# Zero products get a second place, a strip of the output bank, and the engines' order tables are laid anew, in an eight-core audio tower kernel

## The chip, the cores and the metric

One Trainium2 chip, all 8 cores (two dies of four). Each core does 8 of the 64 sequences, as 4 pairs; no core speaks to another. The metric is the device time of the slowest core in microseconds (us). Engines are called by their names in the profile: PE is TensorE (matmuls), PEld its weight loads, DVE VectorE, ACT ScalarE, POOL GpSimd, SP SyncE.

## What is computed

The reference is one tower of five blocks on x of 64 x 375 x 64 (sequences, time, features), cut here to what matters:

```
h = tok(x)                        # 4 dense layers with tanh, then a strided convolution: 375 -> 188 tokens
h = h + attn0(layernorm(h))       # 32 heads of width 2, causal, softmax
h = h + moe(layernorm(h))         # 16 experts, the best 2 per token, layernorm at the end
h = h + attn1(layernorm(h))       # 8 heads of width 8; each query keeps its 56 largest scores (30% of 188)
h = h + ffn(layernorm(h))         # two-layer ffn with gelu, for the 93 best-scored tokens of a sequence only
```

The zero products of this case belong to none of these: they multiply a zeroed tile by itself, and nobody reads what they leave.

## The kernel before, in words

The work of a core is cut into named steps, and each engine walks a table of such names, written out by hand (strings of tokens `step:pair.part`): `PE_ORDER`, `ACT_ORDER`, `POOL_ORDER`, `DVE_ORDER`. Engines meet only by semaphores; each runs its table in order, so a step that waits holds up all behind it.

The steps, by PE's names (lines are those of the profile):

- `tok:i.k`: the first block for pair i. `rows:i.f`: heads of attention 0 laid out by transposes (L740).
- `a:i.0` to `a:i.17`: attention 0 of pair i in 16 steps and two to drain. A step masks and computes scores into one of two double banks (L763, L772), and multiplies the exponentials of two steps ago by the values, into the output bank `ps_y` (L791, L795). Pair 0's second half goes to `ps_v`.
- `y0T`, `yn0T`, `proj0`, `hn1T`, `gate`, `gT` :n: the chain from attention 0 to the experts' gates, with DVE and ACT between them.
- `x:n.0` to `x:n.17`: the 16 experts. Step e computes expert e's first product and its gate rows (L880, L881); each odd step from 3 on adds the second products of two experts into `ps_y` (L897). POOL multiplies between them (L1614), ACT copies (L1352, L1354). n = 0 and 1 are the two sequences of pair 0 apart (188 columns), n = 2, 3, 4 are pairs 1, 2, 3 (376 columns).
- `moeT`, `hn2T`, `qk1`, `fheads` or `heads`: the chain to attention 1. `score:i.k`: its scores, in 8 chunks. `v1` its values.
- `val:i.0` to `val:i.16`: per chunk, two transposes of the kept exponentials (L1063 to L1065), a copy by ACT after each (L1452), and the products with the values (L1077).
- `y1T`, `yn1T`, `proj1`, `h3T`, `route`, `ffz0`, `ffz1`, `ffo`, `ffT`: the rest of a pair. `spread` (L1130, L1134) lays out the router's scores for DVE.
- `idle:b.m`: m zero products of 256 columns in bf16 into score bank b (`stand_in`, L1164). They can stand only where the score banks are free, thus not within attention 0 or the experts.

DVE does the normalisations and above all the selection (`topk`, L2033 and L2038): 32 chunks of 39 picks (a MAX8 or MATCH_REPLACE8 each), 1,248 in all, 312 for each pair. `max:i.k` (L2021) is the first maximum of a chunk. Picks have no place of their own: at each of 309 points of DVE's program `fill()` takes as many picks as the next entry of the selection table `FILLS` says, and `rest:0` at the end would take what is left. `lk:0` is the last chunk's subtraction (L2047). `ba:i` starts with L1880 on `ps_u`, `yn:n` with L1880 on `ps_vx` (from n = 2 on) or `ps_u`; `ch:i.k` (L2090 to L2113) are the twelve operations which rank the tokens of pair i and choose among them; the last is followed by the store of that pair.

Per pair, the order of dependence is: `tok`, `rows`, `a`, gates, `x`, `qk1`, scores, first maximum, exponentials (ACT), 39 picks per chunk (DVE), exponentials of what was not kept (ACT), a subtraction (POOL), `val`, back chain. Pair i + 1 runs its first three blocks while DVE selects for pair i; `yn:3` is pair 2's step between the attention 0 and its experts, and comes on DVE behind the 312th pick.

Of the kernel before, what the change touches and what calls it, by code (L numbers as in the profile page):

```python
# [21 lines left out]
P = 128  # L22
# [202 lines left out]
score:0.5 idle:3.11 score:0.6 idle:3.13 score:0.7 rows:2.0 idle:3.13 y0T:2 rows:2.1 idle:3.15 yn0T:2 idle:3.5 proj0:2
rows:2.2 rows:2.3 idle:3.6 rows:2.4 idle:3.32 hn1T:2 rows:2.5 rows:2.6 gate:2 idle:3.53 rows:2.7 idle:3.3 gT:2
idle:3.6 tok:3.0 x:2.0 v0:2 x:2.1 tok:3.1 x:2.2 x:2.3 val:0.0 tok:3.2 x:2.4 x:2.5 tok:3.3 x:2.6 x:2.7 tok:3.4 val:0.1
x:2.8 x:2.9 x:2.10 tok:3.5 x:2.11 x:2.12 x:2.13 tok:3.12 x:2.14 x:2.15 tok:3.13 a:2.0 x:2.17 a:2.1 a:2.2 v1:0 a:2.3
moeT:2 val:0.2 val:0.3 a:2.4 val:0.4 a:2.5 a:2.6 val:0.5 val:0.6 a:2.7 a:2.8 hn2T:2 a:2.9 qk1:2 a:2.10 val:0.7 a:2.11
a:2.12 val:0.8 a:2.13 val:0.9 a:2.14 val:0.10 a:2.15 val:0.11 val:0.12 a:2.16 a:2.17 idle:3.3 heads:1 y0T:3 score:1.0  # L230
yn0T:3 val:0.13 proj0:3 score:1.1 rows:3.0 score:1.2 val:0.14 rows:3.1 score:1.3 hn1T:3 val:0.15 rows:3.2 gate:3
val:0.16 rows:3.3 score:1.4 rows:3.4 score:1.5 y1T:0 rows:3.5 score:1.6 rows:3.6 yn1T:0 score:1.7 proj1:0 scored:1
idle:1.4 gT:3 idle:1.34 rows:3.7 x:3.0 x:3.1 v0:3 x:3.2 h3T:0 x:3.3 route:0 x:3.4 ffz0:0 x:3.5 x:3.6 x:3.7 x:3.8
ffz1:0 x:3.9 x:3.10 ffo:0 v1:1 x:3.11 x:3.12 x:3.13 ffT:0 x:3.14 x:3.15 a:3.0 val:1.0 a:3.1 x:3.17 a:3.2 a:3.3 moeT:3
val:1.1 a:3.4 val:1.2 val:1.3 a:3.5 a:3.6 val:1.4 a:3.7 a:3.8 val:1.5 a:3.9 hn2T:3 a:3.10 qk1:3 a:3.11 val:1.6 a:3.12
val:1.7 a:3.13 a:3.14 a:3.15 a:3.16 a:3.17 val:1.8 idle:3.37 y0T:4 idle:3.13 heads:2 score:2.0 val:1.9 score:2.1
yn0T:4 proj0:4 score:2.2 val:1.10 score:2.3 hn1T:4 gate:4 score:2.4 val:1.11 score:2.5 score:2.6 val:1.12 val:1.13
score:2.7 scored:2 idle:1.9 val:1.14 idle:1.4 val:1.15 idle:1.20 val:1.16 idle:1.3 gT:4 y1T:1 idle:1.6 yn1T:1 x:4.0
x:4.1 x:4.2 proj1:1 x:4.3 x:4.4 x:4.5 h3T:1 x:4.6 x:4.7 x:4.8 v1:2 route:1 x:4.9 x:4.10 x:4.11 x:4.12 ffz0:1 x:4.13
ffz1:1 x:4.14 x:4.15 x:4.17 ffo:1 moeT:4 idle:3.1 ffT:1 idle:3.22 val:2.0 idle:3.42 val:2.1 idle:3.7 val:2.2 hn2T:4  # L240
idle:3.7 qk1:4 val:2.3 idle:3.8 val:2.4 idle:3.25 val:2.5 idle:3.7 val:2.6 idle:3.61 val:2.7 heads:3 score:3.0
score:3.1 score:3.2 val:2.8 val:2.9 val:2.10 val:2.11 score:3.3 val:2.12 val:2.13 score:3.4 score:3.5 val:2.14
val:2.15 val:2.16 y1T:2 yn1T:2 score:3.6 proj1:2 h3T:2 route:2 ffz0:2 score:3.7 ffz1:2 scored:3 idle:1.74 ffo:2
idle:1.6 ffT:2 idle:1.6 val:3.0 idle:1.92 val:3.1 v1:3 spread:0 val:3.2 val:3.3 val:3.4 val:3.5 val:3.6 val:3.7
val:3.8 val:3.9 val:3.10 val:3.11 val:3.12 val:3.13 spread:1 val:3.14 val:3.15 val:3.16 y1T:3 yn1T:3 proj1:3 spread:2
h3T:3 route:3 ffz0:3 spread:3 ffz1:3 ffo:3 ffT:3
# [87 lines left out]
def audio_tower(nc, dram, out):  # L334
    with ExitStack() as ctx:
# [287 lines left out]
        def _(pe):  # L623
# [1587 lines left out]
```

## Time and profile before

| | us |
|---|---|
| time, median of 3 runs | 663.12 |
| lowest and highest run | 658.19, 663.19 |
| time of the profiled execution | 658.39 |
| its span on the slowest core (core 6) | 656.9 |
| spans of the other cores | 648.2 to 656.3 |
| PE busy, DVE busy, ACT busy, POOL busy on core 6 | 533.5, 516.4, 433.5, 162.6 |

The profiled execution's time is its slowest span and 1.5 us around it. Busy times are sums over the whole span; which engine holds up the end differs from stage to stage. "PEclk" is the clock that the chip grants TensorE, as a share of 2.4 GHz: 0.50 is 1.2 GHz and 1.00 is 2.4 GHz, and nothing between occurs but by averaging over a window.

### The profile page before, as it was taken

What the parts mean: (1) busy time and instruction counts of PE and PEld (TensorE: products, weight loads), DVE (VectorE), ACT (ScalarE), POOL (GpSimd) and SP (SyncE); (2) the same over time, 40 slices, a digit from 0 to 9 for tenths busy, and PEclk for the clock granted to TensorE, in tenths of its full rate; (3) what the DMA queues carried; (4) which work ended last, traced back from release to release, by engine and by line L of the source; (5) the groups of instructions that cost most, each with busy time, mean ns of one, the idle gap of its engine ahead of it and who ended that gap; (6) DMA issues with size and microseconds to landing.
All of it is one profiled execution on the core that took longest, in us unless ns stands there. A gap on an engine that the chain in (4) does not pass through costs nothing.

```text
span 656.9 us, 16434 instructions; the slowest of 8 cores (648.2 to 656.9 us)
## 1 busy us (share of the span) xinstructions
PE 533.5 (81%) x4563; PEld 339.1 (52%) x4563; DVE 516.4 (79%) x2506; ACT 433.5 (66%) x1196; POOL 162.6 (25%) x196
## 2 busy tenths in 40 slices
PE   5798889888998988987889997687789685945765
PEld 3675455554577445465543556453267442833542
DVE  5461323255979999908999999999999999999955
ACT  3367886679785988698779877657845754632331
POOL 7010043330211381142045214105604200211100
PEclk9899886889799999785599999589989655975555
DMA  6000000000000000000000000000000000000000
GB/s 206 27 2 2 1 3 0 1 2 2 3 1 2 2 1 2 2 2 2 1 0 2 2 2 2 1 1 2 0 1 2 1 0 2 1 0 1 1 7 18
DMA packets 1765, 5.23 MB, mean 8 GB/s; under 512 B 162, under 2 KB 1038, under 8 KB 1548
## 3 DMA queue, kind: packets, MB, share of 16 engines
q1 hardware_dynamic: 1676, 4.18, 2.0%
q8 instruction: 38, 0.62, 0.4%
q14 instruction: 51, 0.42, 0.2%
HBM read 3.80 MB, written 0.39 MB: 6 GB/s over the span
## 4 chain that ended last, share of the span: by engine, by line
PE 35%; DVE 27%; issue 22%; ACT 12%; POOL 1%; DMA 1%; DVEq 1%; ACTq 0%; SPq 0%; POOLq 0%
DVE w_s L2038 10%; DVE m L2033 7%; PE ps_s L1164 5%; PE ps_s L763 3%; PE ps_vx L1077 3%; PE ps_y L791 2%; PE ps_s L880 2%; PE ps_s L772 2%; DVE m L2021 2%; PE ps_u L1063 2%; ACT pt L1452 1%; ACT squared L1512 1%; PE ps_y L897 1%; PE ps_vx L686 1%; PE ps_u L1065 1%
## 5 line engine op out<-in xcount | busy, mean ns | idle before, releaser
L2038 DVE MATCH_REPLACE8 w_s<-m,w_s 128x188 f32<-128x188 f32 x672 | 219.9, 334 | 0.0
L2033 DVE MAX8 m<-w_s 128x8 f32<-128x188 f32 x576 | 168.3, 338 | 0.7 <-issue 0.5
L1164 PE MATMUL ps_s<-still 128*128 128x256 bf16 x854 | 108.8, 285 | 0.4 <-ACT w_s L1422 0.4
L1164 PEld LDWEIGHTS ps_s<-still 128*128 128x128 bf16 x854 | 86.0, 103 | 17.6 <-issue 4.1
L1614 POOL TENSOR_TENSOR hp<-hrg 128x376 f32<-128x376 f32 (+1 forms) x80 | 65.5, 830 | 113.7 <-ACT hrg L1354 99.6
L1619 POOL TENSOR_TENSOR e_s<-e_s,w_s 128x564 f32<-128x564 f32 x31 | 42.7, 1381 | 131.3 <-ACT w_s L1444 109.4
L880 PE MATMUL ps_s<-hn1T,pack_up 128*128 128x376 f32 (+1 forms) x160 | 63.2, 483 | 5.2 <-ACT hrg L1354 5.1
L1316 ACT ACTIVATE e<-ps_s 128x752 f32<-128x752 f32 x64 | 51.3, 801 | 10.9 <-PE ps_y L795 9.4
L1452 ACT COPY pt<-ps_u 128x380 f32<-128x380 f32 x64 | 30.0, 468 | 42.6 <-PE ps_u L1065 42.3
L1352 ACT ACTIVATE hrg<-ps_s,pack_down 128x376 f32<-128x376 f32 (+1 forms) x80 | 41.3, 517 | 18.9 <-PE ps_s L881 18.3
L1077 PE MATMUL ps_vx<-pt,vp 128*32 128x188 f32 (+2 forms) x384 | 38.7, 357 | 17.2 <-ACT pt L1452 17.1
L2038 DVE MATCH_VALUE_LOAD w_s<-m,w_s 128x8 f32 x672 | 50.4, 75 | 2.0 <-ACT e_s L1432 2.0
L763 PE MATMUL ps_s<-hidden_keys,ident_b 128*128 128x496 bf16 x128 | 41.6, 410 | 5.9 <-ACT e L1317 4.5
L1077 PEld LDWEIGHTS ps_vx<-pt,vp 128*32 128x32 f32 x384 | 31.2, 143 | 25.8 <-issue 23.6
L1444 ACT ACTIVATE w_s<-w_s,nmax 128x188 f32<-128x188 f32 x93 | 35.0, 445 | 13.7 <-DVE w_s L2038 13.6
L880 PEld LDWEIGHTS ps_s<-hn1T,pack_up 128*128 128x128 f32 x160 | 27.9, 211 | 26.2 <-issue 24.5
L1432 ACT ACTIVATE e_s<-w_s,nmax 128x188 f32<-128x188 f32 x96 | 36.3, 441 | 3.9
L1063 PE MATMUL ps_u<-pack_tok,e_s 128*128 128x128 f32 x64 | 23.5, 366 | 17.6 <-ACT pt L1452 15.8
L897 PE MATMUL ps_y<-hp,pack_down 128*64 128x376 f32 (+1 forms) x160 | 31.2, 469 | 7.5 <-POOL hp L1614 7.3
L772 PEld LDWEIGHTS ps_s<-qT,kT 15*128 15x128 bf16 x512 | 19.1, 97 | 30.3 <-issue 30.1
L791 PE MATMUL ps_y<-e,vp 128*32 128x188 f32 x448 | 31.5, 357 | 1.8 <-ACT e L1317 1.7
L1354 ACT COPY hrg<-ps_s 128x376 f32<-128x376 f32 (+1 forms) x80 | 32.6, 408 | 0.0
(379 smaller groups left out, 991.2 us busy)
## 6 DMA issues: line engine op xcount, KB each, us to landing
pack_up<-in_up SPq DMA_DIRECT2D x1, 1160.5 KB, 11.5
x_in<-in_x SPq DMA_DIRECT2D x4, 187.5 KB
pack_attn<-in_attn SPq DMA_DIRECT2D x1, 602.5 KB, 8.7
pack_down<-in_down SPq DMA_DIRECT2D x1, 585.5 KB, 12.6
out<-x_in SPq DMA_DIRECT2D x4, 94.0 KB
pack_tok<-in_tok SPq DMA_DIRECT2D x1, 322.0 KB, 4.9
pack_taps<-in_taps SPq DMA_DIRECT2D x1, 275.4 KB
hsum<-in_rows SPq DMA_DIRECT2D x1, 2.5 KB
```

Source lines behind the costliest of these rows:

```text
L763: pe.matmul(ps_s[n % 2][:, b, 0:2 * UNIT], ident_b[:], hidden_keys[:].unsqueeze(1).broadcast_to([P, 2, UNIT]), start=True, stop=False, ski ...
L791: pe.matmul(o[32 * c:32 * c + 32, T * u:T * u + T], vp0[0][:, u, w], e0[:, n % 2, c, 0:T], start=(m == 0), stop=False, skip_group_check=True)
L880: pe.matmul(bank(e % 2)[:, c], w1e[:, e, :], hn1T_room[:, c], start=True, stop=True)
L897: pe.matmul(ps_y[r:r + D, c], w2e[:, e, :], hp[:, e % RING, c], start=(e == 1), stop=(e >= E - 2), skip_group_check=True).then_inc(*pe_f.s ...
L1077: last = pe.matmul(ps_v[32 * g:32 * g + 32, T * u + n0:T * u + n1], vp1[m][:, u, 32 * h:32 * h + 32], pt[m][:, at:at + n1 - n0], start=(j ...
L1164: pe.matmul(bank(b)[:, 0:STAND_IN], still[:, 0:P], still[:], start=True, stop=True)
L1316: act.activation(dst[:, :, :, 0:T], src[:, :, :, 0:T], ACT.Exp)
L1352: act.activation(hr[:, e % RING, c], bank(e % 2)[:, c], ACT.Relu, bias=b1e[:, e:e + 1])\
L1614: pool.tensor_tensor(hp[:, e % RING, c], hr[:, e % RING, c], hg[:, e % RING, c], ALU.mult).then_inc(*pool_f.step(f"hp{e}"))
L1619: pool.tensor_tensor(e_s[:, k], e_s[:, k], w_s[:, k], ALU.subtract).then_inc(*pool_t.step(f"kept{k}"))
L2033: dve.max(m8[:, k, t, :], w_s[:, k, t, :]).then_inc(*dve_t.step(f"k{k}r{r}m{t}"))
L2038: dve.match_replace(w_s[:, k, t, :], m8[:, k, t, :], w_s[:, k, t, :], NEG)\
```

## The change

It adds a second kind of zero product. It multiplies 128 columns of the zeroed tile and adds the result into columns 384 to 511 of the output bank `ps_y`, which attentions and experts leave alone (they use columns 0 to 375); it starts no new sum (`start=False`), so it clears nothing of the sums beside it. `busy:0.m` in `PE_ORDER` is m of them.

```
+            def stand_by(_, many):
+
+
+                for _ in range(many):
+                    pe.matmul(ps_y[:, 3 * P:4 * P], still[:, 0:P], still[:, 0:P], start=False, stop=False, skip_group_check=True)
...
-                      "score": scores1, "val": values1, "idle": stand_in, "ffz0": lambda i, _: back_ffz(i, 0), "ffz1": lambda i, _: back_ffz(i, 1)}
+                      "score": scores1, "val": values1, "idle": stand_in, "busy": stand_by, "ffz0": lambda i, _: back_ffz(i, 0), "ffz1": lambda i, _: back_ffz(i, 1)}
```

All four order tables and `FILLS` are new. One line of `PE_ORDER` after, from the experts of pair 0's first sequence:

```
+tok:2.5 x:0.2 yn0T:1 x:0.3 proj0:1 x:0.4 x:0.5 x:0.6 busy:0.2 rows:1.0 busy:0.25 x:0.7 x:0.8 x:0.9 x:0.10 rows:1.1
```

No other step of the reference's work is added, dropped or changed in shape. Counted in the tables: before, `idle` stands at 47 places with 854 products and `busy` at none; after, `idle` at 59 places with 874, and `busy` at 50 places with 700. By stage, from PE's tables:

| stretch of PE's table | idle before | idle after | busy after |
|---|---|---|---|
| start to `y0T:3` | 366 | 327 | 306 |
| `y0T:3` to `heads:3` | 310 | 194 | 394 |
| `heads:3` to `val:3.0` | 86 | 0 | 0 |
| `val:3.0` to `y1T:3` | 92 | 285 | 0 |
| `y1T:3` to the end | 0 | 68 | 0 |

The names in the rows below are those of the tiles; lines after L211 stand 4 higher in the changed kernel, and L1174 is the new product. PE in the middle of the experts of pair 0's first sequence (L880, L881, L897 an expert's products; L740 a transpose of pair 1's heads), before:

```order
L880 MATMUL ps_s<-hn1T,pack_up 128x188
L881 MATMUL ps_s<-gT,pick 128x188
L897 MATMUL ps_y<-hp,pack_down 64x188 x2
L880 MATMUL ps_s<-hn1T,pack_up 128x188
L881 MATMUL ps_s<-gT,pick 128x188
L740 MATMUL ps_vx<-ident_b,zq 128x94 x8
L880 MATMUL ps_s<-hn1T,pack_up 128x188
```

The same place after:

```order
L901 MATMUL ps_y<-hp,pack_down 64x188 x2
L884 MATMUL ps_s<-hn1T,pack_up 128x188
L885 MATMUL ps_s<-gT,pick 128x188
L1174 MATMUL ps_y<-still 128x128 x2
L744 MATMUL ps_vx<-ident_b,zq 128x94 x8
L1174 MATMUL ps_y<-still 128x128 x25
L884 MATMUL ps_s<-hn1T,pack_up 128x188
```

The products stand in the same order, with 27 zero products around the transposes. PE after the last chunk's values (L1077) to the end of pair 3, before:

```order
L1077 MATMUL ps_vx<-pt,vp 32x60
L1015 MATMUL ps_u<-pack_tok,y 94x128 x4
L1099 MATMUL ps_vx<-hsum,ones 94x256
L1002 MATMUL ps_u<-pack_tok,yn 128x94 x2
L1111 MATMUL ps_vx<-pack_attn,x_room 94x128 x2
L1130 MATMUL ps_s<-x_in,ones 94x376
L1134 MATMUL ps_s<-ones,x_in 94x1 x4
L1009 MATMUL ps_u<-pack_tok,hn 64x94 x4
L1123 MATMUL ps_u<-x,pack_up 1x376
L1141 MATMUL ps_vx<-x,pack_up 128x376
```

The same stretch after:

```order
L1168 MATMUL ps_s<-still 128x256 x6
L1019 MATMUL ps_u<-pack_tok,y 94x128 x4
L1103 MATMUL ps_vx<-hsum,ones 94x256
L1168 MATMUL ps_s<-still 128x256 x10
L1006 MATMUL ps_u<-pack_tok,yn 128x94 x2
L1168 MATMUL ps_s<-still 128x256 x6
L1115 MATMUL ps_vx<-pack_attn,x_room 94x128 x2
L1168 MATMUL ps_s<-still 128x256 x45
L1013 MATMUL ps_u<-pack_tok,hn 64x94 x4
L1168 MATMUL ps_s<-still 128x256 x7
L1127 MATMUL ps_u<-x,pack_up 1x376
```

Here zero products of the old kind stand between the steps of the chain, 68 from the first to the last of them, and `spread:2` (L1130, L1134) has moved to before the last chunks. On DVE the counts of picks before two marks stay: 312 before `yn:3` and 936 after it, in both kernels. Between `lk:0` and `ba:3` DVE now has 16 ranking operations instead of 13, as `ch:0.0` and two of pair 1 moved there.

## Rows read from the trace of the kernel before

**Rows 1.** Cores: span and mean granted TensorE clock.

```profile
core 1: 648.2 us, clock 0.837
...
core 6: 656.9 us, clock 0.817
```

**Rows 2.** The page's 40 slices of the span, core 6, three of its lines.

```profile
PE   5798889888998988987889997687789685945765
...
DVE  5461323255979999908999999999999999999955
...
PEclk9899886889799999785599999589989655975555
```

**Rows 3.** Windows, core 6: busy us (x instructions) of each engine, then clock.

```profile
0.00:158.20 158.20, 132.11 (x1267) 85.61 (x1267) 60.49 (x196) 107.30 (x302) 41.56 (x69) 0.89 0.08 26
158.20:293.80 135.60, 123.27 (x1263) 77.35 (x1257) 115.55 (x577) 108.04 (x285) 39.51 (x45) 0.90 0.01 2
293.80:622.90 329.10, 256.55 (x1955) 163.90 (x1956) 321.03 (x1644) 210.03 (x589) 81.57 (x82) 0.78 0.01 2
622.90:656.90 34.00, 21.55 (x86) 12.22 (x85) 19.35 (x91) 8.19 (x24) 0.00 (x0) 0.50 0.04 12
```

**Rows 4.** DVE's timeline at `yn:3`, and the last subtraction, `ba:3`, last multiplication.

```profile
293.82 0.95 DVE L1880 RECIPROCAL rec<-ps_vx 94x128 f32<-94x128 f32 x1 [14.69 <-PE ps_vx L1015]
...
622.91 1.04 DVE L2047 TENSOR_TENSOR e_s<-e_s,w_s 128x188 f32<-128x188 f32 x3
...
631.21 0.35 DVE L1880 RECIPROCAL rec<-ps_u 94x32 f32<-94x32 f32 x1 [2.50 <-PE ps_u L1015]
...
639.48 0.42 DVE L2069 TENSOR_TENSOR hsum<-h,hn 94x256 f32<-94x256 f32 x1
...
651.89 0.42 DVE L2109 TENSOR_TENSOR x_in<-ps_u,taken 94x256 f32<-94x256 f32 x1 [1.86 <-PE ps_u L1157]
```

**Rows 5.** Windows of the half clock before `yn:3` (8 windows), their sum; PE before it.

```profile
27.30:30.70 3.40, 3.40 (x14) 2.24 (x15) 0.00 (x0) 1.34 (x3) 0.23 (x1) 0.53 0.00 0
...
95.70:109.40 13.70, 13.63 (x66) 8.72 (x63) 3.56 (x19) 10.02 (x42) 4.76 (x8) 0.51 0.01 2
...
269.80:283.40 13.60, 13.60 (x115) 7.38 (x118) 8.47 (x40) 9.01 (x22) 3.88 (x3) 0.51 0.01 2
sum 61.30, PE 60.99 PEld 34.95 DVE 30.06 ACT 40.20 POOL 14.62; mean PE 7.62 PEld 4.37 DVE 3.76 ACT 5.03 POOL 1.83
...
27.30:293.10 265.80, 238.29 (x2412) 150.64 (x2413) 160.63 (x737) 206.12 (x562) 67.66 (x93) 0.88 0.01 2
```

**Rows 6.** PE's timeline: the same products at half and at full clock.

```profile
101.09 0.83 PE L740 MATMUL ps_vx<-ident_b,zk 94*128 94x94 bf16 x8
102.77 0.89 PE L897 MATMUL ps_y<-hp,pack_down 128*64 128x188 f32 x4
...
119.16 0.50 PE L740 MATMUL ps_vx<-ident_b,zq 94*128 94x94 bf16 x8
...
120.83 0.54 PE L897 MATMUL ps_y<-hp,pack_down 128*64 128x188 f32 x4
...
267.07 0.58 PE L763 MATMUL ps_s<-hidden_keys,ident_b 128*128 128x496 bf16 x2
...
271.89 1.03 PE L763 MATMUL ps_s<-hidden_keys,ident_b 128*128 128x496 bf16 x2
```

**Rows 7.** The zero products of before: one stretch of PE's timeline, their weight loads.

```profile
568.29 10.21 PE L1164 MATMUL ps_s<-still 128*128 128x256 bf16 x92
...
L1164 PEld LDWEIGHTS ps_s<-still 128*128 128x128 bf16 x854 | 86.0, 103 | 17.6 <-issue 4.1
```

**Rows 8.** Windows with many zero products, 176 to 210, and without them, the end.

```profile
176.00:210.00 34.00, 30.81 (x329) 25.09 (x329) 30.28 (x155) 25.45 (x69) 6.23 (x9) 1.00 0.01 2
...
583.80:656.90 73.10, 42.37 (x200) 25.82 (x200) 58.45 (x296) 18.60 (x49) 4.82 (x4) 0.50 0.02 6
```

**Rows 9.** Windows, core 6: from the residual sum to the last multiplication.

```profile
639.48:651.89 12.41, 10.08 (x30) 4.61 (x30) 8.46 (x43) 2.94 (x7) 0.00 (x0) 0.50 0.05 16
```

More of the change, by code:

```diff
@@ L225 @@
[L225 to L244, printed above, removed]
@@ L245 @@
-val:3.8 val:3.9 val:3.10 val:3.11 val:3.12 val:3.13 spread:1 val:3.14 val:3.15 val:3.16 y1T:3 yn1T:3 proj1:3 spread:2
-h3T:3 route:3 ffz0:3 spread:3 ffz1:3 ffo:3 ffT:3
+tok:0.0 idle:3.8 tok:0.1 idle:3.11 tok:0.2 idle:3.16 tok:0.3 idle:3.3 wc:0.0 tok:0.4 idle:3.9 tok:0.5 idle:3.10 wc:0.1
+idle:3.27 tok:0.12 idle:3.6 tok:0.13 idle:3.13 tok:1.0 v0:0 idle:3.1 tok:1.1 idle:3.22 tok:1.2 idle:3.18 tok:1.3
+idle:3.11 tok:1.4 rows:0.0 rows:0.1 rows:0.2 idle:3.3 rows:0.3 rows:0.4 tok:1.5 rows:0.5 a:0.0 a:0.1 rows:0.6 a:0.2
@@ new lines @@
+a:2.15 val:0.10 a:2.16 a:2.17 heads:1 val:0.11 y0T:3 score:1.0 yn0T:3 val:0.12 proj0:3 score:1.1 val:0.13 hn1T:3
+rows:3.0 score:1.2 score:1.3 val:0.14 gate:3 rows:3.1 val:0.15 score:1.4 rows:3.2 val:0.16 rows:3.3 score:1.5
+score:1.6 rows:3.4 rows:3.5 score:1.7 y1T:0 yn1T:0 gT:3 rows:3.6 proj1:0 x:3.0 rows:3.7 x:3.1 v1:1 v0:3 x:3.2 h3T:0
+x:3.3 x:3.4 busy:0.9 x:3.5 route:0 x:3.6 x:3.7 ffz0:0 x:3.8 ffz1:0 busy:0.24 ffo:0 x:3.9 x:3.10 x:3.11 x:3.12 x:3.13
+busy:0.24 x:3.14 x:3.15 a:3.0 a:3.1 x:3.17 ffT:0 a:3.2 moeT:3 val:1.0 a:3.3 busy:0.4 a:3.4 val:1.1 busy:0.51 val:1.2
@@ new lines @@
+a:3.5 busy:0.28 hn2T:3 a:3.6 val:1.3 a:3.7 busy:0.10 val:1.4 a:3.8 val:1.5 qk1:3 a:3.9 a:3.10 a:3.11 val:1.6 busy:0.31
+a:3.12 a:3.13 busy:0.1 a:3.14 busy:0.17 a:3.15 val:1.7 a:3.16 busy:0.11 a:3.17 idle:3.6 y0T:4 idle:3.4 heads:2 yn0T:4
+val:1.8 score:2.0 score:2.1 val:1.9 val:1.10 proj0:4 score:2.2 val:1.11 score:2.3 score:2.4 val:1.12 val:1.13 hn1T:4
+gate:4 val:1.14 score:2.5 score:2.6 score:2.7 gT:4 x:4.0 x:4.1 x:4.2 val:1.15 val:1.16 x:4.3 y1T:1 busy:0.15 yn1T:1
+busy:0.11 proj1:1 v1:2 x:4.4 x:4.5 x:4.6 busy:0.38 h3T:1 busy:0.14 route:1 ffz0:1 x:4.7 x:4.8 busy:0.3 ffz1:1 x:4.9
@@ new lines @@
+busy:0.34 ffo:1 x:4.10 busy:0.27 x:4.11 x:4.12 x:4.13 x:4.14 ffT:1 x:4.15 busy:0.42 x:4.17 moeT:4 val:2.0 idle:3.38
+val:2.1 idle:3.44 val:2.2 hn2T:4 idle:3.5 val:2.3 qk1:4 idle:3.43 val:2.4 idle:3.7 val:2.5 idle:3.7 val:2.6 idle:3.7
+val:2.7 idle:3.22 val:2.8 idle:3.7 val:2.9 idle:3.4 heads:3 val:2.10 val:2.11 score:3.0 score:3.1 val:2.12 score:3.2
+val:2.13 val:2.14 score:3.3 score:3.4 val:2.15 val:2.16 y1T:2 yn1T:2 score:3.5 proj1:2 h3T:2 route:2 score:3.6 ffz0:2
+ffz1:2 ffo:2 score:3.7 ffT:2 val:3.0 v1:3 spread:0 val:3.1 spread:1 idle:3.34 val:3.2 idle:3.7 val:3.3 idle:3.12
@@ L247 @@
+val:3.4 idle:3.7 val:3.5 idle:3.7 val:3.6 idle:3.7 val:3.7 idle:3.118 val:3.8 idle:3.7 val:3.9 idle:3.7 val:3.10
+idle:3.7 val:3.11 spread:2 idle:3.38 val:3.12 idle:3.7 val:3.13 idle:3.7 val:3.14 idle:3.7 val:3.15 idle:3.7 val:3.16
+idle:3.6 y1T:3 idle:3.10 yn1T:3 idle:3.6 proj1:3 idle:3.45 h3T:3 idle:3.7 route:3 ffz0:3 spread:3 ffz1:3 ffo:3 ffT:3
 """
 ACT_ORDER = """
-tok:0.0 tok:0.1 tok:0.2 tok:0.3 tok:0.4 tok:0.5 ra:0 tok:0.12 tok:0.13 wc:0.0 rb:0 keys0:0.0 tok:1.0 keys0:0.1 tok:1.1
-v0:0 tok:1.2 keys0:0.2 rows:0.0 tok:1.3 wc:0.1 rows:0.2 rows:0.4 tok:1.4 a:0.0 a:0.1 rows:0.6 tok:1.5 a:0.2 a:0.3 ra:1
```

118 lines of the change are left out of this document (62 added, 56 removed), and 12 rows, old and new, of the table FILLS.

## The prediction, before the result was known

> **What bounds the kernel now.** I read the views in this order: cores, the 40 slices, windows by stage, DVE's timeline at its longest waits, then PE's timeline at both clocks. The cores run the same program in 648.2 to 656.9 us, and the faster has the higher mean clock [rows 1]: the clock decides something. The slices show how [rows 2]. DVE is at most half busy in most of the first ten slices, near 90% or more from there on but for one slice, and half busy in the last two. PE is at 70 to 90% almost everywhere, while its clock goes back and forth, and is at half in all of the last four slices.
>
> The windows give four stages [rows 3]. Until 158.2 there is nothing to pick: DVE works 60 of 158 us and waits for the chain through PE, ACT and POOL. From 158.2 to 293.8 DVE takes the 312 picks of pair 0; it has none left at 279.13 and waits 14.69 us for PE's y0T:3, which opens yn:3 [rows 4]. From 293.8 to 622.9 DVE works 321.0 of 329.1 us: it alone is the bound, and what PE does there is hidden. From 622.9, after the last subtraction, a chain of PE, ACT and DVE runs down for 34 us.
>
> So there are three terms: when PE reaches y0T:3 (every us earlier is a us earlier for 936 picks, down to the 14.69 us that DVE waits there, and further as DVE's picks begin earlier too); what DVE's bound stretch loses in waits, now 329.1 - 321.0 = 8.1 us; and the last 34 us.
>
> **Term 1: the way to y0T:3.** Before it lie eight windows at half clock, 61.3 us with 60.99 us of PE work in them, so PE has no wait left there [rows 5]. The same products at either clock: eight transposes 0.83 and 0.50 us, an expert pair's second products 0.89 and 0.54, an attention step's mask 1.03 and 0.58 [rows 6]. At full clock they take 0.60, 0.61 and 0.56 of the time, so about 0.41 goes: 61 x 0.41 = 25 us. That is what half clock costs PE before y0T:3.
>
> What fell ahead of the drops is work with gaps in it: experts and attentions, where no zero products could stand. Where many of them stood, from 176 to 210, the clock stayed at 1.00 [rows 8]. Zeros thus hold it, and I expect 700 more of them in experts and attentions to hold most of it. I take four fifths of the 25 us, 20, with bounds 0 (the half clock stays) and 25.
>
> The price is 306 new products before y0T:3. The trace has none of 128 columns; the nearest rows are the transposes, bf16 from a load of the array each and 94 columns: 0.50 / 8 = 0.0625 us at full and 0.83 / 8 = 0.104 at half clock [rows 6]. From above there is the old product of 256 columns, 10.21 / 92 = 0.111 us [rows 7]. 306 x 0.0625 = 19 us; bounds 0 (all in waits) and 306 x 0.111 = 34. From 27.3 to 293.1 PE is idle 265.8 - 238.3 = 27.5 us [rows 5], in waits of 0.3 to 1.5 us for ACT and DVE which zero products may fill, and at full clock these waits grow. I let half of the 19 us lie on the path: 9.5. The change in the old kind, 366 to 327, lies in waits and counts nothing. Term 1 is 9.5 - 20 = -10.5 us. Does DVE allow it? Its wait of 14.69 us covers it, even if its first picks came no earlier.
>
> On one point the skill speaks against this. The row of the zero products' weight loads has 103 ns for 128 columns [rows 7]. The Trainium skill (TensorE: Matmul & The Clock Gate, section LDWEIGHTS) says a load takes its columns divided by 1.2 GHz, 107 ns for 128, whatever follows. The trace agrees with that duration, but the transposes come every 62 ns, each with a load of its own, so loads overlap there; by the rule the sum would be that of the first rival below.
>
> **Term 2: the bound stretch.** The picks, 936, and all other DVE work stay the same; one ranking operation leaves it. PE idles 329.1 - 256.6 = 72.5 us in it [rows 3], and 394 new products cost 25 us, fewer old ones give back 116 x 0.111 = 13 before heads:3. That is hidden behind the picks. The 193 more old products after val:3.0 lie where PE waits for kept chunks: it works 42 of 73 us at half clock [rows 8]. The stalls of 8.1 us can shrink to 0, or grow where picks, laid anew, meet exponentials that are not ready. I take 0, bounds -6 and +6.
>
> **Term 3: the last 34 us.** It runs wholly at half clock [rows 3]. Now 68 zero products stand in it, and 285 before it. From the last subtraction to ba:3 it takes 631.21 - 622.91 = 8.3 us [rows 4]. PE's part shrinks by 3, but 16 ranking operations come first instead of 13: 0.96 for the subtraction and about 6 for them, 7.0; -1.3 us. From ba:3 to hsum the chain is mostly DVE and ACT: yn1T and proj1 give 0.6. From hsum, 639.48, to the last multiplication, 651.89, are 12.4 us [rows 4], in which PE works 10.1 us and DVE 8.5 [rows 9]; 0.41 of PE's is 4.1. That would leave 8.3, but DVE's own ranking, with the short waits between its steps and less the two operations that moved ahead, needs about 8.9: -3.5. Term 3 is -5.4 us; bounds 0 (half clock stays) and -7.5 (DVE's ranking hides better). The 68 products take 68 x 0.111 = 7.5 us, in waits for ACT and DVE of at least that length; at half clock they would overrun by about 3.
>
> **The sum.** -10.5 + 0 - 5.4 = -15.9 us. Against the profiled execution's 658.39 us that is 642.5. That execution lies 4.7 us below the median of the runs, 663.12, and near their lowest. A steadier clock should narrow this spread; I add a fifth of it, as an estimate, and forecast 643.5 us, 3.0% under the median. Worst and best of the bounds add to 0 + 34 + 6 + 3 and to -25 - 6 - 7.5 = -38.5; neither end is likely, as the costs and the gains hang on the same clock.
>
> **The rivals.**
> 1. *The new products cost as much as the old, 0.107 us.* For it speaks the load's row of 103 ns [rows 7]; against it the transposes' pace [rows 6]. Then 306 cost 33 us; 27.5 us of waits take up half of that, 16 are on the path, and term 1 is -4. The sum is -9.4: 649 to 650 us.
> 2. *PE is not what y0T:3 waits for.* ACT works 206 of 266 us before it [rows 5], with many short steps in a fixed order, and POOL's gains sit in the chain to heads. If ACT's order sets y0T:3, a faster PE only waits longer: term 1 is -2 and term 3 stays, 651 to 656 us. Against it: at half clock PE has no gap at all (60.99 of 61.3).
> 3. *The clock falls all the same, and the zero products are then only ballast: slower.* The place is the experts and attentions before y0T:3, at 0.104 us each [rows 6]: 306 x 0.104 = 32 us, half of it on the path, +16. With the end as well at half clock, +3, it is 677; with the end at full clock 658.4 + 16 - 5.4 = 669. It decides as soon as what fillers put on the path exceeds what the clock gives back, at a share regained under two fifths (0.4 x 25 = 10 against 9.5). For it: at 98 us PE was busy without a gap and still had 1.2 GHz [rows 5]. Against it: 176 to 210 [rows 8].
> 4. *The new orders trip DVE in its bound stretch.* The selection table takes picks at other points; if exponentials of pair 1 to 3 come late once or twice, 5 to 10 us go, and the sum is -6 to -11: 648 to 653.
>
> **How the numbers follow.** My forecast's own case (634 to 648 us) has 0.50; rival 1 has 0.12, rival 2 0.15, rival 3 0.11, rival 4 0.12. This kernel's measurement tells about 1% from no change, 6.6 us: faster means under 656.5, slower over 669.7. Faster are the forecast, rivals 1 and 4, and a good part of 2: 0.78. Within 1% are the rest of 2 and a mild form of 3: 0.14. Slower is the rest of 3: 0.08. The range is 632 to 660 us: it holds the forecast, rivals 1, 2 and 4, and leaves out rival 3 and a gain of over 31 us.
>
> **What would show it.** In the changed kernel's profile: the new products at about 60 ns each and 700 in number; windows at half clock before y0T:3 of 15 us or less, against 61; yn:3 on DVE at 279 to 288 us instead of 293.8, with a wait ahead of it of 5 to 14 us; from there to the last subtraction still 323 to 335 us; full clock in the last 34 us, and these down to 28 or 29; the cores' spans within 5 us. Wrong would be: yn:3 at 292 or later with a full clock (rival 2) or with a half one (rival 3), products at 100 ns (rival 1), or over 335 us from yn:3 to the last subtraction (rival 4).

## The result, and the profile after

The changed kernel takes 630.56 us, the median of 4 runs (630.28 to 634.0), against 661.7 us (658.19 to 663.19) for four runs of the kernel before. The ratio is 0.955, 95% interval 0.949 to 0.960. The forecast was 643.5 us and its range 632 to 660: the direction was right, and the gain, 31 us, was larger than the range allowed: the time lies 1.4 us under its low end. The profiled execution takes 630.28 us with a span of 628.7, 28.2 us less than the span before.

Cores of the changed kernel (answers to [rows 1]): slowest and fastest lie 4.2 us apart, against 8.7.

```profile
core 0: 628.7 us, clock 0.887
...
core 5: 624.5 us, clock 0.897
```

Three lines of its 40 slices (answers to [rows 2]). The clock is now full in most of the first 17 slices. In the middle, where DVE alone is the bound, it still falls; in the last slices it is full until shortly before the end.

```profile
PE   5899898999999999958899996689999560699995
...
DVE  5471424347999999789997999999999999999986
...
PEclk9999989899999999976799999589999655569997
```

Its windows by stage (answers to [rows 3]): before the first pick, to `yn:3`, to the last subtraction, to the end.

```profile
0.00:146.70 146.70, 129.41 (x1412) 88.95 (x1412) 61.52 (x199) 107.29 (x303) 41.37 (x69) 0.97 0.09 28
146.70:267.95 121.25, 115.59 (x1366) 75.76 (x1364) 114.89 (x574) 105.36 (x279) 39.80 (x45) 1.00 0.01 2
267.95:600.12 332.17, 272.04 (x2359) 180.93 (x2359) 323.67 (x1642) 209.09 (x591) 82.01 (x82) 0.82 0.01 2
600.12:628.70 28.58, 20.26 (x152) 13.93 (x149) 19.53 (x93) 8.17 (x24) 0.00 (x0) 0.84 0.05 15
```

DVE's marks (answers to [rows 4]), and its longest wait in the bound stretch, at a place where the kernel before waits 0.58 us. The wait ahead of `yn:3` is down from 14.69 to 4.77 us: 9.9 of the 25.9 us came out of it, and the other 16 from picks that began, and were done, earlier (at 263.2 us instead of 279.1).

```profile
267.95 0.95 DVE L1890 RECIPROCAL rec<-ps_vx 94x128 f32<-94x128 f32 x1 [4.77 <-PE ps_vx L1019]
...
341.47 0.42 DVE L1983 TENSOR_TENSOR yn<-hn,ps_vx 94x256 f32<-94x256 f32 x1 [4.08 <-PE ps_vx L929]
...
600.12 1.04 DVE L2057 TENSOR_TENSOR e_s<-e_s,w_s 128x188 f32<-128x188 f32 x3
...
606.87 0.35 DVE L1890 RECIPROCAL rec<-ps_u 94x32 f32<-94x32 f32 x1
...
614.48 0.42 DVE L2079 TENSOR_TENSOR hsum<-h,hn 94x256 f32<-94x256 f32 x1
...
623.67 0.42 DVE L2119 TENSOR_TENSOR x_in<-ps_u,taken 94x256 f32<-94x256 f32 x1 [0.17 <-DVE taken L2110]
```

All of the half clock before `yn:3` (answers to [rows 5]): two windows, 10.3 us, where there were eight with 61.3.

```profile
76.90:83.80 6.90, 6.36 (x47) 4.11 (x47) 2.16 (x13) 6.63 (x14) 1.14 (x2) 0.51 0.01 1
121.30:124.70 3.40, 3.40 (x11) 1.92 (x12) 1.48 (x5) 1.87 (x8) 1.32 (x3) 0.50 0.00 0
```

Twenty-five new products in PE's timeline (answers to [rows 7]): 1.56 us, 0.062 each, at full clock.

```profile
91.28 1.56 PE L1174 MATMUL ps_y<-still 128*128 128x128 bf16 x25
```

The group of their weight loads: one lasts 99 ns, longer than load and product take together in a row of them.

```profile
L1174 PEld LDWEIGHTS ps_y<-still 128*128 128x128 bf16 x700 | 40.9, 99 | 8.5 <-issue 6.2
```

By the terms of the prediction, on the slowest core of each profile:

| term | predicted | measured |
|---|---|---|
| 1: start of `yn:3` (293.82 to 267.95) | -10.5 | -25.9 |
| 2: from there to the last subtraction (329.1 to 332.2) | 0 | +3.1 |
| 3: from there to the end (34.0 to 28.6) | -5.4 | -5.4 |
| sum | -15.9 | -28.2 |

So one term failed, and by much. The experiments ask why.

### The profile page after: what moved, and what is told of

It is laid out like the page before. It is cut to its first block, busy times and chain, and to the rows that moved or that the text cites. A ratio compares the mean times of both kernels' runs of the same rounds, so it can differ in the third digit from the quotient of the medians.

```text
span 628.7 us, 17869 instructions; the slowest of 8 cores (624.5 to 628.7 us)
## 1 busy us (share of the span) xinstructions
PE 537.3 (85%) x5283; PEld 359.6 (57%) x5283; DVE 519.6 (83%) x2506; ACT 429.9 (68%) x1194; POOL 163.2 (26%) x196
## 4 chain that ended last, share of the span: by engine, by line
DVE 37%; issue 26%; PE 23%; ACT 11%; DVEq 1%; DMA 1%; POOL 1%; ACTq 0%; SPq 0%; POOLq 0%
DVE w_s L2048 13%; DVE m L2043 9%; PE ps_s L884 3%; DVE m L2031 3%; PE ps_y L1174 2%; PE ps_y L901 2%; PE ps_s L767 2%; PE ps_y L795 2%; PE ps_s L776 1%; DVE hrg L2100 1%; ACT squared L1522 1%; ACT w_s L1454 1%; DVE hrg L2103 1%; PE ps_vx L1081 1%; DMA pack_tok<-in_tok 1%
## 5 line engine op out<-in xcount | busy, mean ns | idle before, releaser
L1174 PE MATMUL ps_y<-still 128*128 128x128 bf16 x700 | 48.1, 221 | 0.0
L1174 PEld LDWEIGHTS ps_y<-still 128*128 128x128 bf16 x700 | 40.9, 99 | 8.5 <-issue 6.2
L767 PE MATMUL ps_s<-hidden_keys,ident_b 128*128 128x496 bf16 x128 | 37.4, 374 | 2.0 <-ACT e L1327 1.9
L1081 PE MATMUL ps_vx<-pt,vp 128*32 128x188 f32 (+2 forms) x384 | 31.2, 304 | 5.7 <-ACT pt L1462 5.5
L776 PEld LDWEIGHTS ps_s<-qT,kT 15*128 15x128 bf16 x512 | 17.7, 92 | 26.3 <-issue 26.3
L1081 PEld LDWEIGHTS ps_vx<-pt,vp 128*32 128x32 f32 x384 | 25.4, 121 | 11.8 <-issue 10.2
## 6 DMA issues: line engine op xcount, KB each, us to landing
pack_down<-in_down SPq DMA_DIRECT2D x1, 585.5 KB, 12.9
```

The lines of the kernel that those rows point to most:

```text
L767: pe.matmul(ps_s[n % 2][:, b, 0:2 * UNIT], ident_b[:], hidden_keys[:].unsqueeze(1).broadcast_to([P, 2, UNIT]), start=True, stop=False, ski ...
L1081: last = pe.matmul(ps_v[32 * g:32 * g + 32, T * u + n0:T * u + n1], vp1[m][:, u, 32 * h:32 * h + 32], pt[m][:, at:at + n1 - n0], start=(j ...
L1174: pe.matmul(ps_y[:, 3 * P:4 * P], still[:, 0:P], still[:, 0:P], start=False, stop=False, skip_group_check=True)
```

## The experiments

Where a table below gives `yn:3` or half clock for eight cores, the first is the start of that row on DVE, the second the sum of the windows before it in which the granted clock is 0.50, read for each core of the profiled execution. Steps of PE are dated by their first product. A line of tables in a diff is cut to the tokens that move.

**Products or tables.** Four kernels timed together; the kernel before took 658.88 us beside them.

```
e1  PE_ORDER  all busy:0.n out of the changed tables
e2  PE_ORDER  all busy:0.n behind y0T:3 out
e3  tables of before, all busy:0.n put in behind the same steps (14 products ahead of a:1.17)
e4  PE_ORDER  each busy:0.n before y0T:3 twice as long, 612 in place of 306
```

> The changed kernel with none of the 700 new products; its tables, and the 874 old products, as they are. Clock theory (the new products hold TensorE's clock before yn:3 and lie in waits): half clock comes back before yn:3, 40 to 60 us of it, yn:3 at 285 to 295 us instead of 268, time 645 to 655. Orders theory (the tables laid anew give the gain): yn:3 within 4 us of 268, time 628 to 636. Ballast theory (new products hold the clock but half of their 19 us is on the path): half clock comes back, but PE is rid of 10 us, yn:3 at 278 to 285, time 640 to 646.

> The changed kernel with the 306 new products before y0T:3 alone, the 394 behind it left out. All theories: yn:3 at 268 as before. Clock theory: nothing behind yn:3 hangs on PE, DVE's stretch from yn:3 to the last subtraction stays 330 to 334 us, time 628 to 633. Rival: the 394 products held up pair 2's experts, the wait of 4.1 us on DVE at 341 us goes, and the time is 626 to 628. Other rival: without them the clock falls in pairs 2 and 3 and the stretch grows to over 336, time over 634.

> The kernel before with its own four tables and selection table, and the 700 new products put in behind the same steps as in the changed kernel (14 of them moved ahead of a:1.17). Its old products stay at 854, none in the last 34 us. Clock theory: half clock before yn:3 falls from 61 to under 25 us, yn:3 comes at 270 to 278 instead of 294, the end stays at half clock with 34 us, time 640 to 646. Orders theory: yn:3 not before 288, time 655 to 665. Ballast theory: yn:3 at 280 to 288, time 648 to 655.

> The changed kernel with twice as many new products at each of their places before y0T:3 (612 instead of 306). This measures their price once the clock is held. If they lie wholly in waits with room to spare: yn:3 within 2 us of 268, time 629 to 633. If the waits are just filled by the 306: each further one costs 0.062 us, 19 us, of which 4.8 less than nothing is covered by DVE's wait, so yn:3 at 283 to 288 and time 645 to 650. Half in waits: yn:3 at 275 to 280, time 637 to 642.

| | time | ratio, 95% interval | `yn:3`, mean of 8 cores (range) | half clock before it | `yn:3` to last subtraction, mean | last part |
|---|---|---|---|---|---|---|
| before | 658.88 | 1 | 289.5 (285.5 to 293.8) | 46 (31 to 61) | 328.8 | 34.0 |
| e1, new tables, no products | 644.59 | 0.979 [0.976, 0.981] | 278.9 (275.3 to 280.7) | 50 (41 to 58) | 331.7 | 28.5 |
| e2, the early 306 only | 635.67 | 0.966 [0.963, 0.968] | 267.7 (266.1 to 269.3) | 11 (7 to 14) | 333.1 | 28.5 |
| e3, old tables, products | 670.32 | 1.019 [1.016, 1.022] | 290.4 (288.5 to 291.6) | 20 (14 to 27) | 341.9 | 34.0 |
| e4, early ones doubled | 643.21 | 0.978 [0.975, 0.980] | 279.8 (278.6 to 281.6) | 10 (7 to 14) | 331.0 | 28.5 |
| changed | 630.56 | 0.955 [0.949, 0.960] | 267.9 (266.1 to 269.3) | 11 (7 to 14) | 330.3 | 28.6 |

(The changed kernel's time was taken apart from the others; its ratio is to the kernel before timed beside it. The marks of before come from its first profile.)

Three things follow. First, the tables without a single new product bring `yn:3` forward by 10.6 us at no less half clock (50 against 46): the re-laid orders, which the prediction priced at nothing, are worth about as much as the whole term was to be. Second, the same products in the old tables do hold the clock, 20 us at half instead of 46, and yet win nothing: `yn:3` comes 0.9 us later, the stretch behind it is 13.1 us longer, and the whole kernel becomes 1.9% slower, which none of the three theories had. Third, doubling them costs 12 us of `yn:3` for 306 more, 19 us at 0.0625: about 0.6 of them on the path.

e1's `yn:3` and time are those that the ballast theory named. Its reason, that half of the products' time is on the path, is not borne out in the new tables, as the following shows.

The cores of one profile run the same program and differ mainly in half clock, so a line through eight of them gives its price on the path: 0.25 us of `yn:3` for each us at half clock before, 0.29 in e1 (standard errors 0.03 and 0.05). With it the price of the 306 products comes out for both tables. In the new: 39 us less half clock give 39 x 0.29 = 11.3, measured 278.9 - 267.9 = 11.0, so they cost about 0.3, give or take the 2 us that the line's error makes of 39. In the old: 26.5 x 0.25 = 6.6 given back, measured 0.9 lost, so they cost 7.5, four tenths of their 19 us.

Some stretches are passed wholly at full clock by cores with the products and by cores without, and need no such line. In the new tables `rows:0.0` to `a:0.5` takes 11.4 us with them and 11.2 without, `x:0.8` to `x:1.0` 11.9 and 11.6, and from `a:1.17` to `y0T:2` (10.5), on to `x:2.0` (20.1) and on to `a:2.0` (30.8) nothing changes. In the old ones the first takes 13.9 to 14.5 us in e3 and 12.9 to 13.5 before, the second 13.7 and 12.5. The price of a us at half clock is not one number either: once the products fill PE's waits, the line through the cores is 0.40, in the changed kernel and in e2.

Where the stretch behind `yn:3` grows in e3 is seen in DVE's timeline of its slowest core: late products stand ahead of steps for which DVE then waits (before the last of these waits 42 of them fill PE for 2.52 us, from 483.7). What part of each wait is theirs was not measured.

```profile
368.01 0.42 DVE L1983 TENSOR_TENSOR yn<-hn,ps_vx 94x256 f32<-94x256 f32 x1 [2.39 <-PE ps_vx L929]
...
376.11 0.16 DVE L1786 SCALAR_TENSOR_TENSOR lnt<-lnt 94x4 f32<-94x4 f32 x1 [2.74 <-ACT lnt L1515]
...
408.06 0.95 DVE L1890 RECIPROCAL rec<-ps_vx 94x128 f32<-94x128 f32 x1 [1.86 <-PE ps_vx L1019]
...
490.50 0.42 DVE L1983 TENSOR_TENSOR yn<-hn,ps_vx 94x256 f32<-94x256 f32 x1 [4.12 <-PE ps_vx L929]
```

Why a us at half clock costs 0.28 and not 0.41 is seen in one attention, pair 1's (`a:1.0` to `a:1.17`). Windows of it in e10 on core 3 (no early products, below), in the kernel before on core 1, and in the changed kernel on core 0. In the changed order this window also holds the sixteen transposes of `fheads:1`, 0.83 us, which the old one has behind it.

```profile
130.18:173.77 43.59, 42.19 (x470) 22.10 (x470) 25.39 (x110) 32.81 (x86) 3.56 (x7) 0.61 0.01 2
```

```profile
135.77:170.28 34.51, 28.93 (x453) 16.53 (x454) 25.38 (x113) 30.03 (x83) 3.37 (x7) 0.95 0.01 2
```

```profile
129.51:163.59 34.08, 33.43 (x557) 21.54 (x555) 24.86 (x109) 31.95 (x86) 3.35 (x7) 1.00 0.01 3
```

In e10, for the most part at half clock, PE is busy 42.2 of 43.6 us: PE is the bound. Near full clock without products it is busy 28.9 of 34.5, and ACT 30.0; with them PE is busy 33.4 of 34.1 and the attention is no longer. By these shares ACT, busy 32.0 of 34.1, is the bound at full clock, so part of what a full clock gives PE is only waited away, and the products lie in just that wait. e10's cores say the same: this attention takes them 38.0 us with 14 at half clock and 43.6 with 34, which is 0.28 us for each and leads back to 34.1 at none, without products, where the changed kernel has 34.1 to 34.3 with them.

**Which part of the orders.**

```
e5  of the changed orders those up to a:0.5 of pair 0, then the old ones; no busy
e6  the same up to x:1.15, the end of pair 0's experts; no busy
e7  e6 with the 124 busy products of that stretch
e8  changed kernel, PE_ORDER behind val:3.0:  all idle:3.n out (353)
```

> The kernel before, with the changed kernel's order up to step 5 of pair 0's attention 0 (PE and ACT; DVE one swap), its later order as before, no new zero product anywhere. In the records so far attention step a:0.5 of pair 0 starts at 54.3 to 54.6 us in the kernel before and at 52.2 in the changed tables without products; y0T:0 at 68.3 to 69.5 and at 64.5. Theory A (the re-laid orders win by real work of pair 1's first block pulled into the wait before the first rows): y0T:0 at 65 to 67, yn:3 2 to 5 us before that of the kernel before at a like clock, ratio 0.993 to 0.997. Theory B (the gain lies in the later orders, the start is only clock): yn:3 and the time within 1.5 us of before.

> As the last one, but with the changed kernel's orders up to the end of the experts of pair 0's second sequence (x:1.15, about 137 us of the span), later as before; no new zero product. In the records x:1.15 starts 9 us earlier in the changed tables without products than before (127 against 136 to 138.6), and y0T:3 12 us earlier. Theory A (the orders' gain is made by there, and is handed down to yn:3): x:1.15 at 127 to 129, yn:3 at 279 to 283, time 7 to 9 us under before, ratio 0.986 to 0.990, the last part after the last subtraction still 34 us. Theory B (it is made up again by waits after the cut, since the later orders do not fit): yn:3 at 286 or later, ratio over 0.994.

> The last kernel with the 124 new zero products that stand in that stretch of the changed kernel; none later. Theory A (within new orders they hold the clock at a price below what it gives): half clock before x:1.15 under 10 us, x:1.15 another 0 to 3 us earlier or equal, yn:3 within 3 us of the last kernel's or earlier; ratio 0.980 to 0.990. Theory B (products pay only behind the cut, or only all together): 124 x 0.062 = 7.7 us at half on the path, yn:3 3 to 4 us later than the last kernel's, ratio 0.990 to 0.996.

> The changed kernel without the 353 zero products of the old kind behind val:3.0; everything else stays. Theory A (term 3: the zero products hold the clock in the last part): half clock from the last subtraction to the end, that part 28.5 + 4 to 5.5 = 32.5 to 34 us, the stretch before it unchanged within 1.5 us, the time 4 to 6 us over the changed kernel's (about 635 to 637 beside 630.6). Theory B (the last part is shorter because of the order of ranking and spread): last part 28.5 to 30 us, time within 2 us of the changed kernel's.

e5: 657.66 us, ratio 0.996 [0.993, 0.999]. Mean `yn:3` 288.2 at 47 us of half clock. From `rows:0.0` to `a:0.5` every core now takes 11.2 us (12.3 with 3 us at half clock), against 12.9 to 13.5 before, and from there to `y0T:0` 12.7 against 13.7 or more: the real steps `tok:1.3` and `tok:1.4` have been pulled ahead of `rows:0.0`, into a wait that stood full of zero products. But of some 3 us won there 1.4 arrive at `yn:3` (289.5 - 288.2, and 0.1 for 0.4 us more half clock), which is theory B's; the time, 2.6 us under the 660.31 of the kernel before beside it, is theory A's. The old zero products before `y0T:3` number 362 in e5 and e6 and 366 before, so it is not their count that wins.

e6: 650.06 us, 0.985 [0.978, 0.992]; mean `yn:3` 280.9 at 36 us. At the half clock of before that is 280.9 + 10.7 x 0.27 = 283.8, 5.7 us earlier. Theory A's `yn:3` holds, and the time, 10.3 us under before, is past its 7 to 9; the 9 us that it read from two cores at `x:1.15` contained half clock.

e7: 648.53 us, 0.981 [0.973, 0.988], an interval that holds e6's ratio. Step by step it decides more: at no half clock `x:0.8` to `x:1.0` is 11.9 us in place of 11.6, `rows:0.0` to `a:0.5` 11.4 for 11.2, the others as in e6 within 0.1. The 124 products, 7.7 us of PE, cost some 0.6. Mean half clock before `yn:3` stays at 36 us: up to `x:1.15` it falls from 17 to 13 us (theory A had under 10), behind it, where there are no products, it grows from 19 to 24. Part of theory A only.

e8: 635.72 us, 0.963 [0.957, 0.970]. The last part takes 33.4 us and is wholly at half clock again, the stretch ahead of it is as in the changed kernel. Windows of its last part on its slowest core:

```profile
599.98:633.40 33.42, 17.07 (x60) 8.75 (x60) 19.72 (x93) 8.19 (x24) 0.00 (x0) 0.50 0.04 12
```

So 4.8 of the 5.4 us of term 3 are the zero products' and 0.6 the order's, as theory A has it.

**ACT's order ahead of `y0T:2`.** From `a:1.17` to `y0T:2` all cores take 14.2 us before and 10.5 to 10.8 changed, at full clock.

```
e9   PE   a:1.16 fheads:1 a:1.17 idle:3.7 score:0.4 ... y0T:2       (fheads:1 stood behind a:1.17; 57 idle in place of 81)
e9   ACT  a:1.15 fheads:1 score:0.4 y0T:2 parts:2.0 parts:2.1 ... score:0.7 exps:0.2 exps:0.3
e13  as e9, but ACT's parts:2.0 stands behind a:1.8, and its rows:2.0 ahead of exps:0.3
e14  e6 and e13 together
```

> The kernel before with one thing of the changed orders alone: on PE the sixteen transposes fheads:1 stand ahead of the last attention step a:1.17 instead of behind it, with the stand-ins up to y0T:2 as in the changed kernel (57 in place of 81); on ACT their copy comes at once after a:1.15, and three preparing steps and two exponentials (parts:2.0, keys1:1.2, exps:0.2 and exps:0.3) leave the way to y0T:2. From a:1.17 to y0T:2 all eight cores of the kernel before take 14.2 us and all of the changed kernel 10.5 to 10.8, at full clock. Theory A (ACT's order there is what wins): 10.5 to 11.5 us in that stretch, yn:3 2.5 to 4 us earlier at a like clock, ratio 0.993 to 0.997. Theory B (the work that left comes back on the way to x:2.0, so that nothing is won): x:2.0 and yn:3 within 1 us of before.

> The run e9 again with its own fault mended: there the cast of pair 1's keys for the second pass (parts:2.0) was put behind y0T:2, POOL began its part only then, and ACT waited 2.12 us for it and PE 4.61 us for ACT. Here parts:2.0 stands where the changed kernel has it, in attention 0 behind a:1.8, where ACT waits for PE anyway; all else as in e9. Theory A (the place of ACT's undated work is what wins in this stretch): a:1.17 to y0T:2 10.5 to 11.5 us against 14.2 of before, the attention a:1.0 to a:1.17 within 0.5 us of before at a like clock, yn:3 2.5 to 4 us earlier at a like clock, ratio 0.992 to 0.996. Theory B (the work comes back elsewhere before y0T:3): yn:3 within 1.5 us of before at a like clock, ratio over 0.997.

> e6 (changed orders up to the end of the experts of pair 0's second sequence, no new zero product) and e13's edit together. Theory A (the orders' share of the way to y0T:3 is a sum of places, and these two are most of it): yn:3 11 to 14 us earlier than before at a like clock, thus 274 to 280, and at the tables' without products (275 to 281); time 10 to 13 us under before, ratio 0.980 to 0.985. Theory B (they overlap, as both lead to the same wait of DVE or of ACT): yn:3 and ratio within 1.5 us of e6's (0.985).

e9: 659.99 us, 1.000 [0.998, 1.002]. The stretch takes 15.3 to 16.3 us, 3 to 7 of them at half clock. ACT's timeline shows the fault, an edit that had moved one step too many: the casts wait for POOL, whose work starts only after `parts:2.0`, and PE waits 4.61 us behind them.

```profile
179.60 0.83 ACT L1279 CAST zq<-qk 94x768 bf16<-94x768 f32 x1
180.33 0.84 ACT L1280 CAST zk<-qk 94x768 bf16<-94x768 f32 x1
181.07 0.75 ACT L1281 CAST zq<-negc 94x128 bf16<-94x128 f32 x1
183.94 0.63 ACT L1284 CAST zq<-e 94x512 bf16<-94x512 f32 x1 [2.12 <-POOL resc L1591]
```

e13, mended: 656.0 us, 0.995 [0.994, 0.997]. The stretch takes 10.5 or 10.6 us on all cores, as changed. In ACT's timeline of the kernel before stands what went: between its last exponential of the attention and the copies of the scores there are casts and a selection exponential that nobody waits for yet.

```profile
176.09 0.82 ACT L1280 CAST zq<-qk 94x768 bf16<-94x768 f32 x1
176.82 0.84 ACT L1281 CAST zk<-qk 94x768 bf16<-94x768 f32 x1
177.55 0.75 ACT L1282 CAST zq<-negc 94x128 bf16<-94x128 f32 x1
...
178.60 1.14 ACT L1432 ACTIVATE e_s<-w_s,nmax 128x188 f32<-128x188 f32 x3
179.65 0.76 ACT L1396 COPY qT<-ps_vx 128x752 bf16<-128x752 bf16 x1
```

In the changed kernel those copies follow that exponential at once:

```profile
163.07 0.35 ACT L1327 ACTIVATE e<-ps_s 60x240 f32<-60x240 f32 x1
163.32 0.77 ACT L1406 COPY qT<-ps_vx 128x752 bf16<-128x752 bf16 x1
163.99 0.79 ACT L1406 COPY kT<-ps_vx 128x752 bf16<-128x752 bf16 x1
```

The same edit takes 24 zero products, 24 x 0.111 = 2.7 us of PE, out of this stretch. In the kernel before PE was busy 12.85 and ACT 13.64 of its 14.22 us (core 1), so neither ACT's order nor the fewer products can have won the 3.7 us alone; they were not tried apart.

So theory A's stretch is met, but not its size at `yn:3`: the attention is 1.4 us longer at a like clock (36.8 us with 10 us at half, 35.4 before), `y0T:2` to `x:2.0` some 1.5 (23.5 to 24.2 with 2 us at half, 22.5 to 22.7 before), and `yn:3` comes at 287.9 on average, 1.6 us earlier at 1 us more half clock.

e14: 647.8 us, 0.982 [0.978, 0.985]; mean `yn:3` 279.8 at 36 us, 1.1 us before e6's. Theory A's ratio holds, but not its 11 to 14 us at `yn:3`: both places give 289.5 - 2.9 - 279.8 = 6.8 of the orders' 11.6 us, within theory B's 1.5 us of e6. The rest is spread behind `y0T:2`: at no half clock `y0T:2` to `x:2.0` takes 22.6 us in e14 and 20.1 in e1, `x:2.0` to `a:2.0` 32.2 and 30.8. Which steps win there was not tried.

**The late products, the changed kernel again, and a try at a better one.** The kernel before took 660.34 us beside them and e9.

```
e10  PE_ORDER  all busy:0.n before y0T:3 out of the changed tables
e11  the changed kernel
e12  FILLS     113 before mx:3 and 24 before nh:3, in place of 101 and 36
e12  PE_ORDER  h3T:3 idle:3.7 busy:0.4 route:3 busy:0.2 ffz0:3 spread:3 ffz1:3 busy:0.12 ffo:3 busy:0.10 ffT:3
```

> The changed tables with only the 394 new products behind y0T:3. Theory A (the late ones are hidden behind the picks and take waits of DVE out by holding the clock; the early ones are worth their half clock only): yn:3 at 275 to 281 as in the tables without products, the stretch from there 328 to 332 instead of 330 to 337, time 1 to 4 us under the tables without products, ratio 0.972 to 0.978. Theory B (late ones worth nothing): ratio 0.977 to 0.981, stretch up to 337.

> The changed kernel itself, beside the others on one chip. Both theories: ratio 0.950 to 0.960; spans of the cores within 5 us of each other; half clock before yn:3 7 to 14 us and yn:3 at 266 to 270.

> The changed kernel with 12 picks moved in the selection table from the point behind mx:3 to the point before its first step (113 and 24 instead of 101 and 36), where DVE of four of its cores waits 2.4 to 4.1 us for PE's transposes of the experts' output, and 28 new products placed between the last steps of pair 3 (after h3T:3, route:3, ffz1:3 and ffo:3), where PE waits and the clock is at half. Theory A (that wait is idle time which picks can fill, and the last 11 us at half clock can be had back): the wait is gone or under 1 us, the stretch from yn:3 to the last subtraction 328 to 330 us on every core, the last part 27.5 to 28.5 us, time 1.5 to 4 us under the changed kernel's. Theory B (the picks only push pair 2's chain later and the wait comes back at a later step, the end is set by the copies and the store): time within 1 us of the changed kernel's, or over it.

e10: 642.65 us, 0.972 [0.969, 0.976]. `yn:3` to the last subtraction is 329.7 to 329.9 us on all cores, where e1 has 330.3 to 336.9. So the late products are hidden and take small waits out of DVE, 1.9 us on average here, and 2.8 between e2 and the changed kernel: theory A.

e11: 631.46 us, 0.957 [0.954, 0.960], as the first time; half clock before `yn:3` is 7 to 17 us.

e12: 632.99 us, 0.959 [0.957, 0.962], no better: theory B. The wait of 4.08 us at `mx:3` is gone (0.7 or less on all cores), and 3.3 to 4.2 us come back 23 us later where DVE needs ACT's squares for the next norm of the same chain:

```profile
364.08 0.68 DVE L2020 TENSOR_REDUCE n<-hrg 94x64 f32<-94x512 f32 x1 [4.24 <-ACT hrg L1379]
```

The picks pushed the chain later that the wait belongs to. `yn:3` to the last subtraction takes 331.7 to 333.1 us, against 328.8 to 332.7 in e11. And the 28 products of the last part cost: half clock there falls from 8.4 to 5.5 us on average, and the part takes 28.9 us instead of 28.5. The changed kernel stays the fastest.

## Why the prediction was wrong, and where it was right

- **Term 1, the orders.** The failed step is the one that counted only the change in the old kind of zero products and left all else laid anew at nothing. It is worth 11.6 us, give or take 1: 10.6 in e1's mean `yn:3` and 1.0 for its 3.4 us more half clock. The places shown ahead of the prediction had mostly zero products coming in; the moves of real work (`tok:1.3` and `tok:1.4` ahead of `rows:0.0`, `fheads:1` ahead of `a:1.17`, ACT's casts into the attention) stood in the same tables and were not priced. Their sum was never bounded either, so the range's low end lacked it.
- **Term 1, the clock.** Half clock fell from 61.3 to 10.3 us, as forecast (15 or less). Its price was mis-sized: 0.41 is what it costs PE, 0.28 what it costs the path, as ACT takes over as the bound. 51 x 0.28 = 14.3, not 20. "PE has no wait left there" was right at half clock and wrong at full.
- **Term 1, the products.** Price 0.062 us each, as forecast. That half of their 19 us lies on the path was nearly so in the old tables (7.5 us, e3) and for a second helping (12.2 us, e4). In the new tables the first 306 cost about 0.3, with 2 us of doubt by the line and some tenths by the stretches at full clock: the tables put them where PE waits for ACT. The two errors of size go against each other: -14.3 + 0.3 = -14.0 in place of -20 + 9.5 = -10.5. With -11.6 for the orders that makes -25.6, where -25.9 was measured. The parts come from the same profiles as the sum, so this closes the account and does not test it.
- **Term 2.** +3.1 us on the slowest core, +1.5 in the mean of eight, within its bounds. Half of the cores have a new wait for `moeT:3` of 2.4 to 4.1 us, but other waits shrank, and in all they went from 8.1 to only 8.5 us on the slowest core. The rest is work: DVE is busy 323.7 us there instead of 321.0, with two operations fewer. Most of it lies in two groups of the layernorms: seven operations `cen<-lnt,h` take 4.8 us in place of 3.0, nine of `lnt<-lnt` 2.3 in place of 1.4. That all other DVE work stays the same held for its kind and not for its time; what lengthens these few was not tried.
- **Term 3.** -5.4 us, and in its parts too: from the last subtraction to `ba:3` 6.75 us (7.0 forecast), to `hsum` 0.66 less (0.6), from `hsum` to the last multiplication 9.2 (8.9). Full clock held only until the last 9 us; e8 confirms the cause.
- **From span to median.** The fifth that was added for the spread was wrong as well: cores now have 7 to 14 us of half clock before `yn:3` instead of 31 to 61, the profiled 630.28 us lies beside the median, and of the 4.7 us by which the profile before lay under its median 0.3 are left here and 1.0 in e11.
- **The rivals.** The first (107 ns a product) falls with 0.062. The Trainium skill (TensorE: Matmul & The Clock Gate, section LDWEIGHTS) gives the duration of one load, by which 128 columns take 107 ns, and the trace agrees within 8 ns (99). Read as the price of load and product together, as in the first rival, it does not hold here: the pace of the two is the shorter one. The second (PE is not what `y0T:3` waits for) is half true: ACT is the bound at full clock in the attention shown, which takes a third off the clock's price but leaves the gain. The third, zeros as mere ballast that makes the kernel slower, is what e3 is in the old tables, though not as forecast: the clock held, and the products lay on the path and in DVE's bound stretch. The fourth, stalls of DVE from exponentials that come late, is not seen: the one new wait is for `moeT:3`.

## What to carry to other kernels

Price every part of a re-laid order, even where the edit's headline is something else: compare, step by step, how long each stretch takes at the same clock on several cores. Filler work that holds a clock is free only where the engine waits, so the order that makes those waits and the filler must be laid together; the same filler in another order can lose more than the clock gives. And a slow clock on one engine costs the path only until the next engine becomes the bound: find that engine first.

## What was not expected of the hardware

- Zero operands hold the granted clock: with products of a zeroed tile in PE's waits, the 121 us of attentions and experts from 146.7 to 267.95 run at 1.00; in the same tables without them (e1) there are 41 to 58 us at 0.50 before `yn:3`, 17 to 34 of them in pair 1's attention.
- A 128-column bf16 product with a load of its own comes every 0.062 us at full clock, though the load lasts 99 ns.
- The eight cores run the same program, yet their half clock before `yn:3` differs by up to 30 us, and `yn:3` by 8; steadying the clock took out half of the spread between the cores' spans, and with it time of the slowest core.
